# Attention maxima beside a gated expert layer: turned in the even step, in another PSUM bank, with the second scores last

**Profiler page.** The page is one execution under the profiler, slowest core; times in us unless marked ns, Lnnn a source line. Parts: engine busy times, 40 slices in busy tenths (PEclk is TensorE's granted clock), DMA queues, the critical chain, the costliest instruction groups (busy, mean ns, idle before and its releaser), DMA issues.

```text
span 794.5 us, 17744 instructions
## 1 busy us (share of the span) xinstructions
PE 738.6 (93%) x6288; PEld 606.0 (76%) x6320; DVE 521.3 (66%) x2338; ACT 398.3 (50%) x739; POOL 104.1 (13%) x166
## 2 busy tenths in 40 slices
PE   4888999999999999999999998898999999999997
PEld 3454877878878788787888886666666788897987
DVE  6687666666577665755556559898989865654232
ACT  1444445454445667677676753433342454555443
POOL 6496132020000000000010100000000001000000
PEclk9778999999999999999999999999999999999999
DMA  5626401000001140000000001100000000000000
GB/s 158 194 67 167 109 28 54 2 2 1 2 2 41 54 120 2 2 1 1 1 2 1 2 2 41 40 1 2 1 2 1 1 2 1 8 2 9 1 8 7
DMA packets 22294, 22.70 MB, mean 29 GB/s; under 512 B 3248, under 2 KB 16064, under 8 KB 22208
## 3 DMA queue, kind: packets, MB, share of 16 engines
q1 hardware_dynamic: 22208, 21.57, 9.8%
HBM read 21.04 MB, written 0.52 MB: 27 GB/s over the span
## 4 chain that ended last, share of the span: by engine, by line
PE 81%; DVE 10%; issue 4%; ACT 3%; SPq 0%; DMA 0%; ACTq 0%; DVEq 0%
PE ybank L550 25%; PE hbank L550 22%; PE smax L550 13%; PE sexp L550 11%; PE cbank L550 7%; DVE smax L1095 2%; PE cbank L685 2%; DVE qm_stack L1115 1%; DVE acc L1250 1%; ACT probs L905 1%; DVE q_lo L1036 1%; DVE up_lo L1121 1%; DVE row_max L1095 1%; DVE gelu_t L1230 1%; PE smax L569 0%
## 5 line engine op out<-in xcount | busy, mean ns | idle before, releaser
L905 ACT ACTIVATE probs<-sexp 128x1024 f32<-128x1024 f32 x96 | 98.4, 1025 | 118.4 <-PE sexp L550 118.0
L943 ACT ACTIVATE hidden<-hbank,hid_bias 128x256 f32<-128x256 f32 x256 | 100.5, 475 | 75.4 <-PE hbank L550 75.2
L550 PE MATMUL ybank<-down_a,hidden 128*128 128x128 f32 x1024 | 129.4, 279 | 1.6 <-DVE acc L1250 1.6
L550 PEld LDWEIGHTS ybank<-down_a,hidden 128*128 128x128 f32 x1024 | 119.3, 192 | 8.1 <-issue 2.3
L1095 DVE CUSTOM_DVE_ANT_0 smax<-smax,mask 128x256 f32<-128x256 f32 x224 | 88.2, 455 | 53.1 <-PE smax L550 47.9
L550 PE MATMUL hbank<-normed_hi,up_hi 128*128 128x256 f32 x384 | 116.3, 303 | 1.4 <-ACT hidden L943 1.3
L550 PE MATMUL hbank<-normed_lo,up_hi 128*128 128x256 f32 x384 | 107.8, 281 | 0.0
L550 PE MATMUL hbank<-normed_hi,up_lo 128*128 128x256 f32 x384 | 107.7, 281 | 0.0
L1250 DVE SCALAR_TENSOR_TENSOR acc<-ybank,gate_use,acc 128x128 f32<-128x128 f32 x224 | 67.9, 345 | 50.6 <-PE ybank L550 50.2
L550 PEld LDWEIGHTS hbank<-normed_hi,up_hi 128*128 128x128 f32 x384 | 72.4, 189 | 9.3 <-issue 6.6
L550 PE MATMUL smax<-k_stack,q_stack 32*128 32x256 f32 x480 | 61.3, 329 | 18.6 <-DVE qm_stack L1115 14.0
(11 more groups left out here) (204 smaller groups left out, 1289.8 us busy)
## 6 DMA issues: line engine op xcount, KB each, us to landing
up_in<-in_up_w SPq DMA_DIRECT2D x24, 256.0 KB, 2.6
pre_act<-in_mask SPq DMA_DIRECT2D x16, 256.0 KB, 2.9
glu_w<-in_glu_w SPq DMA_DIRECT2D x3, 512.0 KB, 5.6
x<-in_x SPq DMA_DIRECT2D x4, 128.0 KB, 4.1
ctx_t<-in_ctx_t SPq DMA_DIRECT2D x4, 128.0 KB, 4.0
out<-x SPq DMA_DIRECT2D x4, 128.0 KB, 1.8
wk<-in_wk SPq DMA_DIRECT2D x4, 64.0 KB, 2.8
wv<-in_wv SPq DMA_DIRECT2D x4, 64.0 KB, 2.6
```

The lines of the kernel that those rows point to most:

```text
L550: return nc.tensor.matmul(o, lhs, rhs, **kw)
L905: last = act.activation(probs[:, k % PROBS, :, :, :].rearrange("p j t n -> p (j t n)"), sexp[:, :, :].rearrange("p j n -> p (j n)"), ACT.Exp)
L943: last = act.activation(hidden[:, done % 2, 2 * u + c, :], hbank[:, u, c * S:(c + 1) * S], func, bias=hid_bias[layer][:, e, 2 * u + c:2 * ...
```

**Timings so far.**

- median of 3 runs: 799.37 us (799.29 to 799.38)
- the profiled execution: 796.2 us, span 794.5 us
- TensorE matmuls busy: 738.6 us (93%)
- VectorE busy: 521.3 us (66%)
- ScalarE busy: 398.3 us (50%)
- mean granted clock of TensorE: 0.981
- busy in 560 to 580 us of the span, beside the gated layer: TensorE 18.18, VectorE 18.77, ScalarE 6.86 of 20 us

**Task.**

```python
# per layer l
x = x + tanh(g_xattn[l]) * attention_l(layernorm(x), ctx)
x = x + tanh(g_ffn[l]) * experts_l(layernorm(x))
# attention, one head
scores = q @ k.T / sqrt(8)        # l=2: a band of +-4; l=3: a decay with distance
out = softmax(scores) @ v
# experts of layer 2
expert_e(x) = (silu(x @ w1[e]) * (x @ w3[e])) @ w2[e]
y = shared(x) + sum over the top 2 of score_e * expert_e(x)
```

**Patch.** Beside the gated layer (phases 10 to 13) the maxima are turned into the second half of `ybank`. `turn_max` and `add_max` move from the end of odd step s to even step s + 1: on TensorE behind the first scores of that step and ahead of `down`, on VectorE behind the reductions and ahead of `add_expert`. The first scores of an even step, and the key projection of the next phase, wait for the reductions alone and no longer for `add_max`. `turn_max` waits for the expert addition before it and `add_max` for the down projection of its step, since they share the bank `ybank`. The second scores become the last work of a step, behind the sums and the up projection of expert s + 2; ScalarE's order is unchanged.

```diff
+        def beside_gated(n):
+            return (n - LAG) // LANES == 2
+
         def turn_bank(n):
-            return ybank[:, S:2 * S] if filling(n) else smax[:, 0, 0:S]
+            return ybank[:, S:2 * S] if filling(n) or beside_gated(n) else smax[:, 0, 0:S]
...
@@ kv_project
-                    if n:
+                    if n and beside_gated(n - 1):
+                        pe.wait_ge(max_red, STEPS * n)
+                    elif n:
                         pe.wait_ge(qm_ready, GROUPS * n)
...
@@ max_scores
                         pe.wait_ge(max_red, STEPS * n + s)
-                        if s % 2 == 0:
+                        if s % 2 == 0 and not beside_gated(n):
                             pe.wait_ge(qm_ready, GROUPS * n + s // 2)
...
@@ turn_max
-                    if filling(n) and GROUPS * n + g:
+                    if (filling(n) or beside_gated(n)) and GROUPS * n + g:
                         pe.wait_ge(qm_ready, GROUPS * n + g)
+                    if beside_gated(n):
+                        pe.wait_ge(y_acc, experts_before(n - LAG) + 2 * g + 1)
...
@@ TensorE's steps
+                        if layer == 2 and s % 2 == 0 and 2 <= s <= STEPS:
+                            turn_max(a, s // 2 - 1)
                         if f is not None and 1 <= s <= experts(f // LANES):
                             down(f, s - 1)
...
-                        if a is not None and 2 <= s < STEPS + 2 and not early:
+                        if a is not None and 2 <= s < STEPS + 2 and not early and layer != 2:
                             exp_scores(a, s - 2)
                         if layer in (2, None):
                             sum_step(slot, s)
                             if more:
                                 up(f, s + ahead)
-                            if turn_next and layer == 2:
-                                turn_max(a, s // 2)
+                        if a is not None and 2 <= s and layer == 2:
+                            exp_scores(a, s - 2)
...
@@ add_max
                     dve.wait_ge(max_turned, GROUPS * n + g + 1)
+                    if beside_gated(n):
+                        dve.wait_ge(y_psum, experts_before(n - LAG) + 2 * g + 2)
...
@@ VectorE's steps
+                        if fl == 2 and s % 2 == 0 and 2 <= s <= STEPS:
+                            add_max(a, s // 2 - 1)
                         if f is not None and 1 <= s <= experts(fl):
                             add_expert(f, s - 1)
...
-                        if fl is not None and a is not None and s < STEPS and s % 2:
+                        if fl is not None and a is not None and s < STEPS and s % 2 and fl != 2:
                             add_max(a, s // 2)
```

**Outcome.** Change in run time: +1.0%.

The changed kernel takes 806.55 us (median of 4 runs, 805.70 to 811.61); the kernel before took 799.38 us beside it (799.29 to 799.79). The ratio is 1.0102, 95% interval 1.0060 to 1.0143: slower by about 7 us. Its profiled execution took 805.7 us with a span of 804.0 us, 9.5 us more than the span before. The work is the same: TensorE 738.4 us busy (738.6 before), VectorE 521.0 (521.3), ScalarE 398.3 (398.3).

The account below looks back on a forecast made before the run. The prediction took VectorE to bound the kernel beside the gated layer (busy 18.77 of 20 us). New idle time of 2.5 us a slot, 10 us in four, less 6 us given back, made 4 us slower: 803.4 us, range 797.5 to 809.0.

Parts of the forecast that it names:

- The direction and the chain: Even steps: addition of maxima, second scores, exponentials, tanh, then VectorE's gated product; slower, 803.4 us, chance of slower 0.65.
- step 2: Product about 2.0 us behind the addition, only 0.60 us to fill it: VectorE idle 1.4 us for 0.44 us.
- Steps 4 and 6: Statistics and normalisation cover part of the chain there: 0.6 us more idle in each.
- The odd steps: Second scores now stand behind the next up projections: 0.3 us more a slot.
- What was given back: VectorE's waits at a slot's end for k's high part, 4 us, and for turned maxima, 2 us, in four slots.
- The sum: Over four slots, 10 us of new idle time less 6 us given back: 4 us slower, 803.4 us.
- The other side: TensorE runs ahead, tanh never late, new chain under 1 us a slot: about 797.5 us; chance of faster 0.23.

**Why the prediction came out as it did.**

The main cause of the slowdown: the change moves the addition of the maxima behind the reductions of the even step, and ScalarE, which it leaves as it was, takes the exponentials of those late second scores ahead of a tanh whose input was ready long before. VectorE, the engine that bounds these slots, then waits for that tanh: 16.3 us for 1.2 us before. With only ScalarE's two operations exchanged, the changed kernel took 790.93 us for 806.55; the same exchange in the kernel before did nothing (799.36 us for 799.63). In slot 11, at full clock with either order, the exchange took off 3.5 us (38.22 to 34.72); in slots 12 and 13 a low clock of TensorE came on top.

- **The direction and the chain** were forecast rightly: slower, 803.4 us in a range of 797.5 to 809.0, by the chain from the addition of the maxima to the gated product. I forecast 1.4 us idle in step 2, put together from lengths in the trace before; the trace after shows 1.41 us in slots 12 and 13.
- **Steps 4 and 6** were put at 0.6 us each. They show 0.74 and 0.90 us in slots 12 and 13. In the band slots 10 and 11 less came than forecast: all their waits for the tanh sum to 3.7 us. Over the four slots the even steps' waits are 8.95 us, 7.8 more than the 1.2 us before; the forecast was 8.6 more.
- **The odd steps were mis-sized.** I forecast 0.3 us a slot for them together, 1.2 us in all, since the second scores stand behind the next up projection. They came to 7.4 us. Step 3 shows 0.65 us at full clock, but 2.14 us in slot 12, and step 5 waited 1.87 and 1.85 us. The term I lacked is TensorE's clock. VectorE's new waits leave TensorE idle, the granted clock falls (0.66 from 568 to 572 us), and in odd steps the up projection, the bias and the second scores all lie in the chain. Three odd steps took 5.9 us; the one that ran at full clock took 4.40 us. That is 1.5 us each, by my estimate 4.5 us of the 8.3 us that the four slots grew. The estimate takes 4.40 us as the full-clock length of step 5 as well, and with spare matmuls that held the clock at 1.00, step 5 did take 4.41 us. The remaining 2.9 us of the odd steps' waits are still more than the 1.2 us forecast.
- **What was given back**: I forecast 4 us from VectorE's wait for the high part of k and 2 us from its wait for the turned maxima. Both waits went; they were 5.0 and 2.7 us in the trace before. VectorE's idle time in the four slots grew by 8.5 us (17.9 to 26.4) while its waits for the tanh grew by 15.1, so about 6.6 us were given back, for a forecast of 6.
- **The sum.** The four slots grew by 8.3 us in the profiled executions. Less the estimated 4.5 us for the low clock it is 3.8 us, and 4.8 us if one grants that slot 10 of the kernel before itself had a clock of 0.96 and took 40.95 us where it took 39.91 us at full clock with only ScalarE's order changed. I forecast 4 us. So without the clock the sum was about right, in part because errors cancel (even steps 7.8 us for 8.6, odd ones 2.9 for 1.2, given back 6.6 for 6), and the 3 us missing to the measured 7.2 us are of the size of what the clock took. This split is an estimate from single traces. The kernel whose spare matmuls held the clock at 1.00 in its trace took 808.66 us, and these also delayed the second scores; no run isolates the clock's share in the time.
- **The other side.** I named as the strongest way to a faster kernel that TensorE runs ahead so far that the tanh is never late, at 797.5 us. It did not happen with ScalarE's order as it is, and in step 2 of slot 13 the tanh was not late for want of TensorE: its input was there at 606.31 us and it ran at 611.66. With the order turned VectorE's waits for the tanh are gone, and the time is 790.93 us. I counted the change's gain at 6 us; it is 8.4 us once the chain is cut (799.36 less 790.93).
- Neither the shared bank nor the place of the second scores is the cause. With both as the change has them, and the tanh first, the kernel is the fastest of all. With only the second scores put back to their old place the changed kernel took 807.77 us.

That the tanh can't pass the exponentials fits the Trainium skill's page "TensorE: Matmul & The Clock Gate", section "Architectural detail: the array is 16× 32×32, not 1× 128×128", by which the queues of ScalarE and VectorE are strictly first in, first out. This case's trace agrees: ScalarE was idle for 6.34 us ahead of the exponentials, and for the last 4.4 us of these the input of the tanh behind them was ready.

**What to carry to other kernels.**

When one operation is moved later in a step, look on every engine for what stands behind its consumers in program order, however unrelated: here a tanh with a ready input stood behind exponentials that had become late. Try exchanging those two in the same change. And where a change leaves TensorE with new gaps, they may cost once more through its clock, in whatever matmuls lie in the chain.

**What the runs showed of the hardware.**

In the changed kernel the granted clock fell while TensorE was far from idle. From 564 to 568 us, in slot 12, it was busy for 2.86 of 4.00 us, with one wait of 0.88 us up to 566.46 us. The clock was 1.00 up to 567 us, and from 567.5 to 570.5 us it was 0.50, the lower of its two levels of 2.4 and 1.2 GHz. Ahead of the other two falls in these slots, near 577.5 and 622 us, TensorE had been idle for 1.6 us. In slot 13 the steps of the first fall, with the same wait of 0.88 us and with 3.02 and 3.15 us busy of 4.00, kept 1.00 throughout:

```profile
566.00:567.00 1.00, 0.54 (x4) 0.52 (x4) 0.81 (x3) 0.41 (x2) 0.00 (x0) 1.00 0.00 0
...
568.00:570.50 2.50, 2.50 (x15) 1.96 (x13) 1.85 (x9) 0.00 (x0) 0.00 (x0) 0.50 0.00 0
...
608.00:612.00 4.00, 3.02 (x23) 2.14 (x21) 2.66 (x12) 1.26 (x3) 0.00 (x0) 1.00 0.00 0
612.00:616.00 4.00, 3.15 (x24) 2.57 (x25) 3.66 (x15) 1.17 (x3) 0.00 (x0) 1.00 0.00 0
```

So the same instructions fell to the low clock in one slot and not in the next, and the profiled executions of the experiments differ in which slots have it. The Trainium skill's page "TensorE: Matmul & The Clock Gate", section "What's actually happening", says that the clock depends on how busy TensorE has been recently; the run with spare matmuls, which had 4.00 us busy from 568 to 572 us and a clock of 1.00, agrees. A low stretch nearly doubled the time in which matmuls were issued (from the up projection's four to the next matmul 1.37 us for 0.75 us). That may also be a source of the wide scatter of the changed kernel, 805.70 to 811.61 us: its slowest run had the lowest mean clock, 0.961, where the others had 0.972 to 0.974. But it is not shown: of the kernel with spare matmuls a run at a mean clock of 0.987 took 810.75 us, and one at 0.978 took 806.56 us.
